# Scan and expert groups in one block, with the last unit's chain and routing spread over the first groups

### What does this kernel compute?

```python
# first layer
x_inner, z = jnp.split(layernorm(x) @ W_in.T, 2, axis=-1)
x_conv = silu(depthwise_causal_conv(x_inner, w_conv, b_conv))
delta, Bm, Cm = jnp.split(x_conv @ W_x.T, [256, 256 + 16], axis=-1)
delta = softplus(delta @ W_dt.T + b_dt)
state = exp(d_t[..., None] * A) * state + B_t[:, None, :] * x_t[..., None]   # over 256 steps
y_t = einsum('bds,bs->bd', state, C_t) + x_t * Dv
x = x + layernorm((y * silu(z)) @ W_out.T)
# second layer
flat = layernorm(x)
scores = softmax(flat @ router_w.T + router_bias)
topk_scores, topk_idx = top_k(scores, 4)          # then divided by their sum
h = silu(flat @ gate_w[e].T) * (flat @ up_w[e].T)
expert_out = h @ down_w[e].T                       # e: the token's four experts
out = sum over the four of expert_out * score
out = out + (silu(flat @ sgate_w.T) * (flat @ sup_w.T)) @ sdown_w.T
x = x + layernorm(out)
```

### Which lines change?

The two blocks become one, and the memory of the second is laid over parts of the first that are free by then. The expert weights are loaded in four pieces as the arena's columns come free in the last unit. Group 0 begins behind the last sums; the residual, norms, logits and routing of the last unit and part stand between groups 0 and 17. PSUM has room for one product buffer until the counts of the last routing have been read: the first 20 groups use one and the later ones two. The shared expert's weights come later, six units instead of eight are added during the groups, the picks of the last units stand at later chunks (`add_chunk` goes from 1 + 15(v-8)/2 to 2 + 15(v-6)/2), and the last batch of norms has one unit. The core of the diff:

```diff
-ADDED_IN_GROUPS = 8
+ADDED_IN_GROUPS = 6
+ONE_PRODUCT = 20
...
+        CW = NP2 * UT
+        QW = QN * UT
+        at_state, at_c = A_RING * CW, (A_RING + H_RING) * CW
+        at_shared = at_state + H_RING // 2 * CW
         WGU = ARENA[:, 0:NE * 2 * P].rearrange("p (e c) -> p e c", e=NE)
...
+        WD = ARENA[:, at_c:at_c + NE * P].rearrange("p (e c) -> p e c", e=NE)
+        o = at_shared
...
+            PAB = m.enter_context(nc.psum_tensor("PAB", [P, 2 * UT], F32))
+            PA, PB = PAB[:, 0:UT], PAB[:, UT:2 * UT]
...
+            PXT, PHT = Y[0], Y[1]
+            PY = (RB[1][:, 0:UT], RB[1][:, UT:2 * UT])
...
+            def product_of(step):
+                return RB[0] if step < ONE_PRODUCT or (step - ONE_PRODUCT) % 2 else PAB
+            def counts_at(q):
+                W = NE // 2 * PARTS[q][1] * TPU
+                if q == NPART - 1:
+                    return [[at[:, half * W:(half + 1) * W] for half in range(2)] for at in (PA, PB)]
+                return [[at[:, half * UT:half * UT + W] for half in range(2)] for at in RB]
...
-                for n in range(-2, UNITS + 3):
+                for n in range(-2, UNITS):
                     body(n)
-                sp.wait_ge(s_lgst, 16 * UNITS)
-                sp.dma_start(LG.rearrange("p (u j) e -> p u (j e)", u=UNITS),
-                             lg_dram.rearrange("(u p) c -> p u c", p=P)).then_inc(s_sw, 16)
-                sp.wait_ge(s_stx, 16 * UNITS)
-                load_stage(sp, SCATTERED_IN_SCAN)
-                sp.wait_ge(s_stT, 16 * UNITS)
+                last, last_part = UNITS - 1, NPART - 1
+                for h in range(NH):
+                    sp.wait_ge(s_pz[h], UNITS)
+                for g in range(NX):
+                    load(g)
+                sp.wait_ge(s_cm, UNITS * NPAIR - 2)
+                weights_in(WD[:, 0:NE // 2, :], downT[:, 0:NE // 2, :], s_ew)
+                sp.wait_ge(s_sum, UNITS * NCH - NCH // 4)
+                weights_in(WGU[:, NE // 2:NE, :], gate_upT[:, NE // 2:NE, :], s_ew)
+                load_stage(sp, SCATTERED_IN_SCAN - 1)
+                sp.wait_ge(s_scan, UNITS * NCH)
+                weights_in(WGU[:, 0:NE // 2, :], gate_upT[:, 0:NE // 2, :], s_ew)
+                logits_out(last - 2)
+                sp.wait_ge(s_cm, UNITS * NPAIR)
+                weights_in(WD[:, NE // 2:NE, :], downT[:, NE // 2:NE, :], s_ew)
+                rows_out(last - 1)
+                sp.wait_ge(s_sum, UNITS * NCH)
+                for dst, src in ((sgw, sgateT), (suw, supT), (sdw, sdownT.rearrange("(m p) d -> p m d", p=P))):
+                    weights_in(dst, src, s_sw)
+                turned_out(last - 1)
+                for g in range(ALL_GROUPS + 2):
+                    if g + NX < ALL_GROUPS:
+                        load(g + NX)
+                    if g >= 2:
+                        store(g - 2)
+                    if g == 1:
+                        logits_out(last - 1)
+                    if g == 8:
+                        rows_out(last)
+                    if g == 9:
+                        turned_out(last)
+                    if g == 11:
+                        logits_out(last)
+                    if g == 13:
+                        sp.wait_ge(s_lgst, 16 * UNITS)
+                        sp.dma_start(LG.rearrange("p (u j) e -> p u (j e)", u=UNITS),
+                                     lg_dram.rearrange("(u p) c -> p u c", p=P)).then_inc(s_sw, 16)
+                    if g == 17:
+                        experts_out(last_part)
+                    if g == 19:
+                        sp.wait_ge(s_stT, 16 * UNITS)
+                        for n in range(2):
+                            load_turned(n)
+                    for v in range(SCATTERED_IN_SCAN, UNITS):
+                        if g == 5 + 6 * (v - SCATTERED_IN_SCAN):
+                            sp.wait_ge(s_stx, 16 * (v + 1))
+                            load_stage(sp, v)
...
+                def product_free(step):
+                    if step == 0:
+                        pe.wait_ge(s_scan, UNITS * NCH - 1)
+                    elif step < ONE_PRODUCT:
+                        pe.wait_ge(s_h, step)
+                    elif step == ONE_PRODUCT:
+                        pe.wait_ge(s_pos, NPART)
+                    else:
+                        pe.wait_ge(s_h, step - 1)
...
+                QG = ALL_GROUPS // 4
+                last, last_part = UNITS - 1, NPART - 1
+                pe.wait_ge(s_teo, 16 * last_part)
+                es = dict(experts(0, QG))
+                sum_states(last, 13)
+                es.update(experts(QG, 2 * QG))
+                sum_states(last, 14)
+                sum_states(last, 15)
+                transposed2(last - 1)
+                tokens_T(0)
+                out_proj(last)
+                pe.wait_ge(s_ew, 64)
+                for g in range(ALL_GROUPS):
+                    if g == QG:
+                        pe.wait_ge(s_teo, 16 * NPART)
+                    if g in (QG, 2 * QG):
+                        es.update(experts(g + QG, g + 2 * QG))
+                    gate_up(g, es[g])
+                    tokens_T(g + 1)
+                    if g == 0:
+                        logits(last - 1)
+                    if g == 8:
+                        transposed2(last)
+                    if g == 9:
+                        logits(last)
+                    if g == 12:
+                        pe.wait_ge(s_oh, NPART)
+                        count(last_part, ones16, counts_at(last_part)[0]).then_inc(s_pt, 1)
+                    if g == 13:
+                        count(last_part, from_on16, counts_at(last_part)[1]).then_inc(s_pr, 1)
+                    if g >= 1:
+                        hidden_T(g - 1)
+                    if g >= 2:
+                        down(g - 2, es.pop(g - 2))
+                pe.wait_ge(s_sw, 64)
+                for n in range(UNITS):
+                    for mm in range(HST):
+                        shared_hidden(n, mm)
+                        if n == 0 and mm == 0:
+                            hidden_T(ALL_GROUPS - 1)
+                            down(ALL_GROUPS - 2, es.pop(ALL_GROUPS - 2))
+                        if n == 0 and mm == 1:
+                            down(ALL_GROUPS - 1, es.pop(ALL_GROUPS - 1))
+                        if n > 0 and mm == 1:
+                            shared_down(n - 1)
+                shared_down(UNITS - 1)
...
+                last = UNITS - 1
+                rstd(nmv, nln, nrs, nng, s_nmv, s_nln, s_nrs, s_nng, last - 1)
+                norm2(last - 1)
+                copy_xn2T(last - 1)
+                tokens(0)
+                copy_out(last)
+                for g in range(ALL_GROUPS):
+                    gates(step_of_group(g))
+                    tokens(g + 1)
+                    if g >= 1:
+                        hidden_T(g - 1)
+                    if g == 1:
+                        act.preload_act_table_set(EXP_LN)
+                        rstd(mmv, mln, mrs, mng, s_mmv, s_mln, s_mrs, s_mng, last)
+                    if g == 3:
+                        out_norm(last)
+                    if g == 5:
+                        act.preload_act_table_set(EXP_LN)
+                        rstd(nmv, nln, nrs, nng, s_nmv, s_nln, s_nrs, s_nng, last)
+                    if g == 7:
+                        norm2(last)
+                    if g == 8:
+                        copy_xn2T(last)
+                    if g == 24:
+                        weights_exp()
...
+                for v in range(SCATTERED_IN_SCAN, UNITS):
+                    if v == PARTS[PART_OF[v]][0]:
+                        pool.wait_ge(s_idx, PART_OF[v] + 1)
+                        pool.wait_ge(s_zero[PART_OF[v]], 16 * GROUPS[PART_OF[v]])
+                    scatter_rows(pool, v, 0, NL)
+                pool.wait_ge(s_stT, 16 * UNITS)
+                pool.wait_ge(s_lgst, 16 * UNITS)
+                pool.wait_ge(s_teo, 16 * NPART)
+                for v in range(UNITS):
+                    gather(v)
...
+                last, last_part, n = UNITS - 1, NPART - 1, PARTS[-1][1]
+                last_residual(last - 1)
+                x2_moments(last - 1)
+                last_bias(nng, nrs, nnm, s_nng, s_nrs, s_nnm, last - 1)
+                last_keep(last - 2)
+                gate(last, 0)
+                gate(last, 1)
                 for g in range(ALL_GROUPS):
                     group_hidden(g)
                     if g >= 2:
                         output(g - 2)
-                    if g == 8:
+                    if g == 0:
+                        evict_logits(last - 1)
+                        pick(last - 1)
+                        out_moments(last)
+                    if g == 2:
+                        last_keep(last - 1)
+                        last_bias(mng, mrs, mnm, s_mng, s_mrs, s_mnm, last)
+                    if g == 4:
+                        last_residual(last)
```

(166 more changed lines are left out.)

581 lines of the change are left out of this document (185 added, 396 removed).

### What does the profiler show before the change?

How to read it: one execution, slowest core, us unless ns; L and a number is a source line. 1 busy time by engine, 2 the same in 40 slices (tenths; PEclk the granted TensorE clock), 3 DMA queues, 4 the chain that set the end, 5 groups by cost and what they waited for, 6 DMA issues and landing times. The chain is left out here.

```text
span 1654.1 us, 19941 instructions
## 1 busy us (share of the span) xinstructions
PE 1422.4 (86%) x5560; PEld 811.1 (49%) x5560; DVE 1320.2 (80%) x1926; ACT 861.8 (52%) x1573; POOL 1169.3 (71%) x764
## 2 busy tenths in 40 slices
PE   5989998998998888989989977725999799999996
PEld 2434444434443343434434322315889699966564
DVE  7999999999999999999999999841433365555665
ACT  5647757756756457566566534313434344422444
POOL 1667667666667568998999958867667477777770
PEclk9999999999999899999999979957999899999999
DMA  6232332432432314333233212275767577742331
GB/s 195 103 124 81 135 110 92 134 110 92 135 110 92 115 62 163 121 113 105 78 114 105 80 59 89 88 266 152 203 193 211 143 197 204 203 113 79 106 104 45
DMA packets 172250, 207.80 MB, mean 126 GB/s; under 512 B 17652, under 2 KB 137204, under 8 KB 163700
## 3 DMA queue, kind: packets, MB, share of 16 engines
q1 hardware_dynamic: 150004, 160.89, 30.8%
q0 software_dynamic: 16384, 33.59, 6.9%
q10 hardware_dynamic: 5760, 12.06, 2.1%
HBM read 129.40 MB, written 77.07 MB: 125 GB/s over the span
## 5 line engine op out<-in xcount | busy, mean ns | idle before, releaser
L907 POOL TENSOR_TENSOR ARENA<-ARENA 128x2048 f32<-128x2048 f32 x128 | 580.0, 4532 | 206.2 <-DVE ARENA L1013 204.8
L1013 DVE TENSOR_TENSOR_SCAN ARENA<-ARENA,RB 128x1024 f32<-128x1024 f32 x256 | 585.4, 2287 | 9.3 <-DVE RB L1007 0.5
L514 PE MATMUL Y<-ARENA,idf 128*128 128x512 f32 x1024 | 495.1, 607 | 15.3 <-POOL ARENA L907 15.2
L788 ACT ACTIVATE ARENA<-dl,Aneg 128x510 f32<-128x510 f32 x512 | 337.4, 710 | 227.7 <-DVE ARENA L1013 226.6
L135 POOL DMA_INDIRECT xs_scratch<-stage,IDX x256 | 252.0, 984 | 88.0 <-issue 70.0
L1419 POOL DMA_INDIRECT rows<-ys_scratch,IDX x256 | 244.0, 953 | 98.9 <-issue 81.3
L1007 DVE TENSOR_TENSOR RB<-xc,RB 128x1024 f32<-128x1024 f32 x256 | 309.5, 1209 | 0.0
L514 PEld LDWEIGHTS Y<-ARENA,idf 128*128 128x128 f32 x1024 | 195.1, 194 | 193.6 <-issue 146.9
L495 PE MATMUL RB<-bcs,selb 96*128 96x512 bf16 x512 | 157.7, 390 | 110.5 <-DVE ARENA L1013 106.6
L1479 PE MATMUL PGU<-ARENA,xgT 128*128 x704 | 171.7, 388 | 15.6 <-issue 13.0
L1652 DVE TENSOR_TENSOR hg<-sg,PGU 128x512 f32<-128x512 f32 x88 | 60.6, 688 | 155.8 <-ACT sg L1548 154.4
(11 more groups left out here) (164 smaller groups left out, 1768.9 us busy)
## 6 DMA issues: line engine op xcount, KB each, us to landing
ARENA<-c_scratch SPq DMA_DIRECT2D x64, 1024.0 KB, 4.6
xs_scratch<-zrow SPq DMA_DIRECT2D x88, 256.0 KB, 6.8
xg<-xs_scratch SPq DMA_DIRECT2D x88, 256.0 KB
ys_scratch<-yo SPq DMA_DIRECT2D x88, 256.0 KB
xn_scratch<-xn SPq DMA_DIRECT2D x16, 256.0 KB, 2.4
xn2T_scratch<-xn2T SPq DMA_DIRECT2D x16, 256.0 KB, 2.0
xs_scratch<-stage,IDX POOLq DMA_INDIRECT x256, 2.3
ARENA<-in_gate_upT ACTq DMA_DIRECT2D x1, 4096.0 KB, 16.2
```

The source lines that it names most:

```text
L514: t = pe.matmul(Y[h][:], idf[:], state[k % H_RING][:, i * UT:(i + 1) * UT], start=False, stop=p == NPAIR - 1 and i == NP2 - 1)
L788: t = act.activation(a[:, i, :, 1:SEQ], dl[:, u % 2, h, :, 1:SEQ], ACT.Exp, scale=Aneg[:, h, n:n + 1])
L907: pool.tensor_tensor(state_pair[p % (H_RING // NH)], state_pair[p % (H_RING // NH)], Cq[n % CQ_RING][:, at_c:at_c + CW].unsqueeze(1).to_br ...
L1013: dve.tensor_tensor_scan(state[k % H_RING], decay[k % A_RING], RB[k % 2][:], 0.0, ALU.mult, ALU.add).then_inc(s_scan, 1)
```

### What were the times without the change?

| | |
|---|---|
| measured time, median of 3 runs | 1658.21 us (1657.8 to 1660.51) |
| the profiled execution's own time, its span | 1656.25 us, 1654.1 us |
| TensorE busy | 1422.4 us (86%) |
| VectorE busy | 1320.2 us (80%) |
| GpSimd busy | 1169.3 us (71%) |
| ScalarE busy | 861.8 us (52%) |

### What happened to the run time?

Faster: a run takes 1.0% less time than it did.

The changed kernel takes 1640.24 us (median of 4, 1637.63 to 1644.36), the kernel before 1658.01 us (median of 4 with the runs beside it). The ratio is 0.9895, with a 95% interval from 0.9868 to 0.9923: faster by about 18 us, which is half of the forecast 36 us and 1 us above the forecast range.

A forecast was written before the change was run, and what follows sets the result against it. The prediction took TensorE to bound the kernel after the scans, with GpSimd as second limit. From 1658 us it took off 58 for the earlier start and added back 22 in charges: 1622 us, range 1606 to 1639.

The forecast's parts named there:

- the path of the gain: TensorE after the scans: bounds the kernel, busy 299.55 of 315 us through the expert groups, nearly idle ahead of them.
- the one on GpSimd: GpSimd's scatters and gathers, the second limit: work not shortened, last gather near 1590 to 1602, end at 1605 to 1617.
- a wait of 17.6 us: GpSimd's wait for VectorE's adds in the kernel before, 17.6 us, which the change was to remove.
- its way to a slower kernel: Insertions stall 20 single-buffered groups over 3 us each, GpSimd's gathers begin later: about 1666 us; chance of slower 0.03.
- The gain at the start: Start of group 0: at about 1075 instead of 1133.00, taking 58 us off TensorE's path.
- The charge for what is put between the groups: Expert groups: 18 us for insertions, table loads and single buffer, 4 us for counts, logits and cold first groups; 22 us.
- The sum: Whole kernel: 1658 - 58 + 22 = 1622 us.

### Why was the prediction half right?

**The direction was right, and so was the path of the gain.** The forecast was that TensorE bounds the kernel behind the scans, so that starting the expert groups during the last unit's chain takes its idle time off. The first product moved from 1133.00 to 1091.71 and TensorE's last product from 1641.28 to 1616.25. The kernel went from 1658.01 to 1640.24 us, a ratio of 0.9895 (0.9868 to 0.9923).

**The step that failed is the one on GpSimd.** The forecast said that GpSimd's work is not shortened, that it would lose a wait of 17.6 us, and that its last gather would start at 1590 to 1602. It started at 1627.5, and the end followed 15.0 us behind it, at 1642.5. This is the main cause of the missing gain. GpSimd is tied to the groups at two places, and the change moved both ties to later groups by more than the groups themselves came earlier. The loads of the rows that it scatters are issued between the groups, six apart. The kernel before issued the first two of the seven ahead of its groups and the others from group 5 on; the change issues all seven between the groups, so each of the other five stands 12 groups later, and the groups there had become slower. The loads were issued 15 to 27 us later, the last at 1267.64 instead of 1245.40; GpSimd waited 42.6 us for them instead of 11.4, and its first gather started at 1292.0 instead of 1269.2. And the first unit's adds, which free the first of its two gather buffers, had been moved from group 45 to group 55, in time from 1310.33 to 1323.38; the third unit's first gather, which needs that buffer, started at 1339.57 instead of 1326.52. The forecast took the wait at these adds as gone. It had named later loads and gathers that begin later, but only as a part of its way to a slower kernel, and its sum put them at nothing.

**With one tie loosened, the other holds the gathers.** With only the loads issued earlier, the waits for them vanished and a single wait of 42.96 us for VectorE's adds took their place: 1642.38 us. With the first six units' adds 8 groups earlier as well it was 1637.32 us, with 39.4 us of waits for adds. With the adds laid along GpSimd's own pace as well (5.9 groups to a unit, 20.65 us at 3.5 us a group; eight units in the groups) the last gather started at 1583.5 and the kernel took 1620.22 us, ratio 0.9776 (0.9760 to 0.9793). So 20 us of the change's gain had been lost there, without any work being larger or smaller. The profiled spans differ by 23.7 us (1642.5 and 1618.8). Some 15 us of that is the end that waited: 1642.5 is 26.2 us behind TensorE's last product, where it is 11.3 us with the gathers freed and was 12.8 before the change. Another 7 us is TensorE's shared-expert stretch, which took 171 us (1436.4 to 1607.5) instead of 178 (1438.3 to 1616.3). It took 171 to 172 us in all four kernels with earlier adds and 175 to 178 in the three with the adds from group 55 on; by what way the adds slow it is not shown. No run freed the adds and left the loads. From the changed kernel's first gather at 1292.0, the 327.2 us that the freed gathers took would put the last one at 1619.2, an estimate, so the loads alone would still hold the end.

In the run with only the loads earlier, GpSimd issued nothing for 42.96 us at the gather whose buffer was taken. The Trainium skill, in "PSUM — Partial Sum Buffer" under "Engine vs sequencer instructions", calls the queues of ScalarE, VectorE and GpSimd "strict FIFO". The wait fits this, but no run here tests it, since every later gather needed later adds too.

**The gain at the start was over-sized.** The forecast had the first product at about 1075, 58 us earlier; it was 41.3 us. Two things set it. The last 3 MB of weights were issued at 1069.9 and 1071.2, although the last scan had ended at 1059.9, because in the same queue the load of another unit's rows waited 10.3 us for a scatter. Beside them TensorE stood for 12.93 us at a read of the 22 expert numbers of later groups. With the gathers freed, that load put behind the weights and the read put off, the first product started at 1079.74; what each of the two gives alone is not shown. That is near the start the forecast had in mind, but it brought nothing: the read then paused TensorE for 9.18 us at group 11, and the kernel took 1623.78 us where the kernel with only the gathers freed took 1620.22. So the start was forecast wrongly, but the gain to be had from it is close to none while the read costs this much.

**The charge for what is put between the groups was about right.** The forecast charged 22 us for insertions, table loads, the single product buffer and slow first groups. The 88 groups took 346.6 us (1091.71 to 1438.31) instead of 327.2 (1133.00 to 1460.21), so the charge measured 19.4 us, 12.7 of it in the first 16 groups: 72.3 us instead of 59.7. About 7 us are the two counts of the last routing, which stood in no group before. With the gathers freed the charge was 18.5 us. The shared expert behind the groups took 181.1 us before the change, 177.9 in the changed kernel and 171.2 with the gathers freed; the forecast had no term for this.

**The sum came near the time of the repaired kernel.** The forecast of 1622 us is 2 us from the 1620.22 us of the kernel with the freed gathers, but partly by luck, as errors cancel: a start 16 us too early (1075 against 1090.7) against a charge 3.5 us too high and 9.9 us that the shared expert gave back.

### What carries over to other kernels?

When work of one engine is moved, list what the other engines have pinned to it, by the place in its program: loads issued "at group g", adds that free a buffer "at group g". Each is a tie to the moved engine's pace, and the engine behind it may have been the second limit already. Removing one such wait only shows the next one, so look at where the last instruction of that engine starts, not at the size of its waits. And compare each tie in time: here the groups started 41 us earlier, and the loads between them were issued 15 to 27 us later.

### What did the runs show of the hardware?

A read of 22 numbers from memory into TensorE's registers had a price that hung on its place. The idle time ahead of the next product was 3.36 us at group 22 of the changed kernel, 9.89 at group 44, 12.93 beside 3 MB of weights, and 9.18 when it was put at group 11. The kernel before had 2.83 and 10.12 at the groups 22 and 44, so the price at these places did not come from the change. What makes the difference between the groups stays open; no run took the reads away. The Trainium skill, in "Runtime: NRT & Kernel Launch" under "Instruction fetch mechanics", puts a register load at about 200 ns, even for many in a row; 22 of them would be 4.4 us by that page, an estimate. The pauses of about 3 us at group 22 bear this out roughly; those of 9 to 13 us are two to three times that.

A pause costs more than its length where TensorE's clock is low behind it. The changed kernel's busy time in stretches (stretch and length, then busy us of PE, PEld, DVE, ACT and POOL, then the granted clock, DMA share and GB/s):

```profile
1055.00:1060.00 5.00, 5.00 (x16) 2.52 (x15) 4.97 (x4) 0.00 (x0) 4.53 (x3) 0.73 1.01 323
1060.00:1065.00 5.00, 1.41 (x4) 0.34 (x2) 4.93 (x14) 0.00 (x0) 4.97 (x2) 0.96 0.85 348
1065.00:1070.00 5.00, 3.75 (x4) 1.18 (x4) 2.61 (x12) 2.18 (x7) 3.92 (x5) 0.50 0.25 95
...
1075.00:1080.00 5.00, 0.00 (x0) 0.00 (x0) 0.00 (x0) 0.00 (x0) 3.78 (x5) 0.50 0.91 342
1080.00:1085.00 5.00, 2.67 (x3) 1.18 (x4) 0.00 (x0) 0.00 (x0) 3.78 (x5) 0.50 0.71 270
```

The granted clock had fallen to 0.50 (1.2 GHz) ahead of the 12.93 us pause, behind a wait of 4.25 us for GpSimd: the four products at 1065.65 took 3.75 us. It was still 0.50 behind the pause, where the eight products of the last two sums took 6.71 us; at a clock of 1.00, in the kernel with the gathers freed, eight of the same form took 3.60 us. Where the read stood at group 11, the clock fell in its pause:

```profile
1120.00:1125.00 5.00, 4.36 (x32) 3.91 (x31) 1.98 (x3) 2.17 (x4) 3.78 (x5) 1.00 0.90 262
1125.00:1130.00 5.00, 0.00 (x0) 0.00 (x0) 1.50 (x14) 0.00 (x0) 3.78 (x5) 0.92 0.71 207
1130.00:1135.00 5.00, 1.46 (x4) 1.20 (x5) 0.00 (x0) 0.00 (x0) 3.78 (x5) 0.50 0.15 50
```

The first gate-and-up product behind that pause took 3.77 us, where one at full clock took 1.89.

With the gathers freed, GpSimd's gathers started every 1.28 us on average (327.2 us for 255 steps), 20.5 us to a unit of 16.
